# Macaron block on one core: value products over quads of row blocks, and one query-key-value product a step later

### What does this kernel compute?

```python
x = x + 0.5 * ffn(layernorm(x))
h = layernorm(x)
q, k, v = h @ Wq, h @ Wk, h @ Wv                  # per head, 1024 x 128
q, k = rmsnorm(q, q_rms_w), rmsnorm(k, k_rms_w)
scores = q @ k.T / sqrt(128) - slope[head] * dist  # causal
attn = softmax(scores)                             # 1024 x 1024, lower triangle
y = rmsnorm(attn @ v, subln_w)
x = x + concat(y) @ Wproj
x = x + 0.5 * ffn(layernorm(x))
```

### What was edited?

The value products go by quads of four row blocks: up to 512 columns a matmul, 12 blocks and 36 matmuls a head, into one PSUM bank for both halves of y. The first quad's products stand at steps 5 and 6 of the head, the second's at steps 0 to 3 of the next body; at steps 4 and 7 there are none. The squares of y are summed and turned into factors half by half, at steps 3 and 6. The last qkv product (token block 7) moves from step 3 to step 4, with its eviction; the copy of v to its high part moves from step 4 to 5, and the second half of y is evicted at step 4, not 2. All query and key transposes now use one bank. The storage of some small tiles is shared.

```diff
+        def qkv_rows(attention, t):
+            first = (2 * t,) if t < HB else ()
+            second = {HB - 1: (), HB: (TB - 1,)}.get(t) if attention else None
+            return first, ((2 * t + 1,) if t < HB else ()) if second is None else second
...
-            def values(i, par, u, part, has_next=True):
...
-                blocks = 2 * u + 2
-                for s in range(part * (u + 1), (part + 1) * (u + 1)):
...
+            def values(i, par, quad, blocks_):
+                if blocks_[0] == 0:
+                    if quad == 0:
+                        pe.wait_ge(s_vlo, i + 1)
+                        need(pe, s_ylo, 2 * i)
+                    else:
+                        pe.wait_ge(s_ylo, 2 * i + 1)
+                last_row = HB * quad + HB - 1
+                pe.wait_ge(s_ptlo, NCH * i + FIRST[last_row] + blocks_[-1] // HB + 1)
+                for block in blocks_:
+                    hi, first = quad_part(pT_hi, quad, block)
+                    lo, first = quad_part(pT_lo, quad, block)
+                    for m, (a, b) in enumerate(((v_hi, hi), (v_hi, lo), (v_lo, hi))):
+                        last = pe.matmul(ps[:, Y_BANK, first:], a[:, par, block, :], b,
...
# TensorE, in the body of a head
+                    if prev and att and t == 6:
+                        sum_squares(i - 1, 1, False, xuse(i, QA) + 1 if nxt else xuse(i, QB) + 1)
...
-                    if prev and t < 2:
-                        values(i - 1, 1 - par, 3, t)
-                    if att and t > 1:
-                        values(i, par, (t - 2) // 2, t % 2, nxt)
+                    if prev and att and t < HB:
+                        values(i - 1, 1 - par, 1, range(2 * t, 2 * t + 2))
...
+                    if att and t in (HB + 1, HB + 2):
+                        values(i, par, 0, range(2 * (t - HB - 1), 2 * (t - HB)))
...
# VectorE, ahead of bias_and_min(n, 0) and qk_sum(n, 1) of step 6
-                    if prev and att and t == 3:
-                        y_norm(i - 1, 1 - par, 0, (0, 1), False)
+                    if prev and att and t in (3, 6):
+                        y_norm(i - 1, 1 - par, int(t == 6), False)
...
# ScalarE, at the end of the step
-                    if prev and att and t == 3:
-                        y_rsqrt(i - 1, 0, slice(0, TB))
...
+                    if prev and t in ((3, 6) if att else (2, 3)):
+                        y_rsqrt(i - 1, int(t != (3 if att else 2)))
```

More of the change, by code:

```diff
@@ L86, in macaron_kernel @@
         stage_a = srow[:, HB * C:].bitcast(BF16)[:, 0:CC * J].rearrange("p (c j) -> p c j", c=CC)
-        PAIR_AT = [8, 0, 8, 0]
-        pT_hi = sb("pT_hi", [P, 14, 2 * P], F32R)
-        pT_lo = sb("pT_lo", [P, 14, 2 * P], F32R)
+        DIAG = 3 * HB + 1
+        QUAD_AT = [0, DIAG + HB * HB]
+        RECT_AT = DIAG
+        PT_CELLS = 2 * DIAG + HB * HB
+        pT_hi = sb("pT_hi", [P, PT_CELLS, P], F32R)
+        pT_lo = sb("pT_lo", [P, PT_CELLS, P], F32R)
+        UNUSED = pT_hi[:, QUAD_AT[0] + 10:QUAD_AT[0] + 12, :].rearrange("p a t -> p (a t)")
         qkv = sb("qkv", [P, TB, 3 * D])
@@ L123, in macaron_kernel @@
         cw_col = sb("cw_col", [P, P])
-        cw_row = sb("cw_row", [TB * E, P])
+        router_rows = qkv[:, :, :].rearrange("p b d -> p (b d)")[:, 20 * P:]
+        cw_row = router_rows[0:TB * E, 3 * P:4 * P]
         cw_dram = nc.dram_tensor("cw_dram", (2, E, T), F32, kind="Internal").ap()
@@ L141, in macaron_kernel @@
         HRING = 4
-        hT_hi, hT_lo = (t[:, 0:2 * HRING, :].rearrange("p a t -> p (a t)").rearrange("p (r t) -> p r t", t=BANK)
+        hT_hi, hT_lo = (t[:, RECT_AT:RECT_AT + HB * HB, :].rearrange("p a t -> p (a t)").rearrange("p (r t) -> p r t", t=BANK)
                         for t in (pT_hi, pT_lo))
@@ L168, in macaron_kernel @@
         gw = sb("gw", [P, CC, E])
-        gw2 = sb("gw2", [P, CC, P], F32R)
+        gw2 = UNUSED.rearrange("p (c k) -> p c k", c=CC)
         gb = sb("gb", [P, TB * E])
         lower = sb("lower", [P, E, E])
-        R = {n: sb("r_" + n, [P, TB * E]) for n in
-             ("z", "a", "u", "w", "lw", "d", "i", "rd", "v", "sp", "L", "mn", "s", "b")}
+        R = {n: (ysqT, router_rows)[k // 8][:, k % 8 * TB * E:(k % 8 + 1) * TB * E] for k, n in enumerate(
+            ("z", "a", "u", "w", "lw", "d", "i", "rd", "v", "sp", "L", "mn", "s", "b"))}
         R |= {"rank": R["d"], "cw": R["w"]}
@@ L178, in macaron_kernel, with y_sums @@
         PT_BANK, M_BANK = 2, 4
-        Y_BANK = (7, 6)
-        X_BANK = (6, 7)
+        Y_BANK = 6
+        X_BANK = (7, 6)
         A_BANKS, B_BANKS, G_BANK, ACC_BANK = (0, 1, 4), (2, 3, 5), 6, 6
         scores = ps[:, 0:2, :].rearrange("p a t -> p (a t)")
-        def y_sums(last_head, halves):
-            cells = slice(halves[0] * HB * CELLS, (halves[-1] + 1) * HB * CELLS)
-            return ps[:, halves[0] if last_head else X_BANK[0], cells]
+        def y_sums(last_head, half):
+            return ps[:, half if last_head else X_BANK[0], half * HB * CELLS:(half + 1) * HB * CELLS]
         s_x = [sem(f"s_x{i}") for i in range(2)]
@@ L246, in xuse, with row_part, quad_part @@
             return 2 + 4 * i + pos
-        def pair_part(pT, t, b0, nb):
-            at = PAIR_AT[t // 2] + b0
-            return pT[:, at:at + nb, (t % 2) * P:(t % 2 + 1) * P]
+        def row_part(pT, t, b0, nb):
+            if t >= HB and b0 == 0:
+                return pT[:, RECT_AT:RECT_AT + HB * HB, :].rearrange("p (s t) d -> p s t d", t=HB)[:, :, t - HB, :]
+            at = QUAD_AT[t // HB] + t % HB
+            return pT[:, at:at + 3 * (nb - 1) + 1:3, :]
+        def quad_part(pT, quad, block):
+            first = max(0, block - quad * HB)
+            at = RECT_AT + HB * block if block < quad * HB else QUAD_AT[quad] + HB * first
+            return pT[:, at:at + HB - first, :].rearrange("p a t -> p (a t)"), first * P
         def chunk_bank(t, c, nb):
@@ L645, in pt_hi @@
                     act.wait_ge(s_pt, ch + 1)
-                    act.activation(pair_part(pT_hi, t, b0, nb), chunk_bank(t, c, nb), ACT.Copy).then_inc(s_pthi, 1)
+                    act.activation(row_part(pT_hi, t, b0, nb), chunk_bank(t, c, nb), ACT.Copy).then_inc(s_pthi, 1)
             def x_hi(use, half, dst, scale):
@@ L664, in y_hi, with y_rsqrt @@
                 need(act, s_fold, 2 * (h - 1) + half + 1)
-                act.activation(ysq[:, half_columns(half)], ps[:, Y_BANK[half], :], ACT.Square).then_inc(s_ysq, 1)
+                act.activation(ysq[:, half_columns(half)], ps[:, Y_BANK, :], ACT.Square).then_inc(s_ysq, 1)
                 need(act, s_pj, 4 * (h - 1) + 2 * half + 2)
-                act.activation(yT_hi[:, half_columns(half)], ps[:, Y_BANK[half], :], ACT.Copy, scale=y_scale[:, :])\
+                act.activation(yT_hi[:, half_columns(half)], ps[:, Y_BANK, :], ACT.Copy, scale=y_scale[:, :])\
                     .then_inc(s_yhi, 1)
-            def y_rsqrt(h, part, blocks):
-                act.wait_ge(s_yt, h + part + 1)
+            def y_rsqrt(h, half):
+                blocks = half_blocks(half)
+                act.wait_ge(s_yt, 2 * h + half + 1)
                 act.activation(y_ln[:, blocks], y_t[:, blocks], ACT.Ln).then_inc(s_yln, 1)
-                act.wait_ge(s_yln, h + part + 1)
+                act.wait_ge(s_yln, 2 * h + half + 1)
                 act.activation(y_f[:, blocks], y_ln[:, blocks], ACT.Exp, scale=-0.5).then_inc(s_yf, 1)
@@ L689, in body @@
                         pt_hi(i, t)
-                    if prev and t == 2:
+                    if prev and not att and t == 2:
                         y_hi(i - 1, 1)
-                    if nxt and t < HB:
-                        qkv_row(n, 2 * t)
+                    if nxt:
+                        for tb in qkv_rows(att, t)[0]:
+                            qkv_row(n, tb)
+                        if t == HB:
+                            for tb in qkv_rows(att, t)[1]:
+                                qkv_row(n, tb)
+                    if prev and att and t == HB:
+                        y_hi(i - 1, 1)
                     if att and t < 2:
                         dst, pos, scale = ((kT_hi, KB, k_scale), (qT_hi, QB, q_scale))[t]
-                        x_hi(xuse(i, pos), 1, half_of(dst, par, 1), scale)
+                        x_hi(xuse(i, pos), 0, half_of(dst, par, 1), scale)
                     if nxt and t in qk_steps(att):
@@ L701, in body @@
                         split_w(i + 2, par, it + 1)
-                    if nxt and t == 4:
+                    if nxt and t == (5 if att else 4):
                         act.wait_ge(s_row, TB * (n + 1))
@@ L709, in body @@
                     if nxt and t < HB:
-                        qkv_row(n, 2 * t + 1)
+                        for tb in qkv_rows(att, t)[1]:
+                            qkv_row(n, tb)
                     if nxt and t == 7:
@@ L723, in body @@
                         qk_rsqrt(n, 0)
-                    if prev and att and t == 3:
```

(102 more changed lines are left out.)

### What did one profiled run look like?

How to read it: one execution, slowest core, us unless ns; L and a number is a source line. 1 busy time by engine, 2 the same in 40 slices (tenths; PEclk the granted TensorE clock), 3 DMA queues, 4 the chain that set the end, 5 groups by cost and what they waited for, 6 DMA issues and landing times.

```text
span 707.2 us, 13641 instructions
## 1 busy us (share of the span) xinstructions
PE 663.2 (94%) x4468; PEld 620.4 (88%) x4468; DVE 518.8 (73%) x1218; ACT 461.0 (65%) x1024; POOL 311.1 (44%) x192
## 2 busy tenths in 40 slices
PE   3889987999999999999999999999999998589997
PEld 2678876989999999999999999999999997568886
DVE  6855663567787967878697787868778798866654
ACT  6444744677786776877677786867778676444442
POOL 3286525345353543635344354534544430204661
PEclk9999997999999999999999999999999999989999
DMA  6282000000010000000000000000000000106500
GB/s 199 80 247 85 1 1 22 2 23 8 24 31 9 24 7 22 7 30 22 7 22 7 22 20 17 22 7 22 7 0 7 8 1 1 48 0 193 137 31 30
DMA packets 18319, 25.78 MB, mean 36 GB/s; under 512 B 2704, under 2 KB 10096, under 8 KB 18288
## 3 DMA queue, kind: packets, MB, share of 16 engines
q1 hardware_dynamic: 18288, 25.38, 12.1%
HBM read 24.26 MB, written 1.11 MB: 36 GB/s over the span
## 4 chain that ended last, share of the span: by engine, by line
PE 80%; DVE 8%; ACT 5%; issue 3%; POOL 1%; DMA 1%; DVEq 0%; SPq 0%; ACTq 0%; POOLq 0%
PE ps L1164 19%; PE ps L1196 14%; PE ps L1145 13%; PE ps L1079 10%; PE ps L1174 8%; PE ps L1112 6%; PE ps L1234 5%; PE ps L1215 4%; PE ps L1058 1%; DVE bn L755 1%; DVE pT_lo L930 1%; DVE x L986 1%; ACT srow L633 1%; DVE srow L771 1%; DMA qT_hi<-cw_dram 1%
## 5 line engine op out<-in xcount | busy, mean ns | idle before, releaser
L930 DVE TENSOR_TENSOR pT_lo<-ps,pT_hi 128x512 fp32r<-128x512 f32 (+1 forms) x192 | 101.8, 551 | 67.9 <-ACT pT_hi L646 67.9
L462 POOL TENSOR_TENSOR sq<-qkv 128x1024 f32<-128x1024 f32 x32 | 60.7, 1897 | 156.9 <-ACT qkv L640 156.9
L640 ACT ACTIVATE qkv<-ps 128x384 f32<-128x384 f32 x128 | 62.4, 489 | 89.1 <-PE ps L1164 87.2
L1145 PE MATMUL ps<-kT,qT_hi 128*128 128x512 f32 (+3 forms) x384 | 109.3, 366 | 5.2 <-DVE qT_lo L935 3.2
L633 ACT ACTIVATE srow<-srow,neg_max 128x128 f32<-128x128 f32 (+7 forms) x128 | 99.1, 774 | 20.3 <-DVE neg_max L919 19.5
L919 DVE CUSTOM_DVE_ANT_0 srow<-ps,alibi 128x128 f32<-128x128 f32 (+7 forms) x128 | 96.3, 753 | 4.8 <-issue 4.8
L468 POOL TENSOR_TENSOR qkv<-qkv,qk_r 128x1024 f32<-128x1024 f32 x32 | 60.7, 1898 | 75.5 <-ACT qk_r L660 75.5
L646 ACT ACTIVATE pT_hi<-ps 128x512 fp32r<-128x512 f32 (+1 forms) x192 | 86.0, 482 | 9.7 <-PE ps L1174 9.2
L1196 PE MATMUL ps<-pT_hi,v_hi 128*128 128x256 f32 x320 | 90.0, 281 | 1.5 <-DVE pT_lo L930 1.5
L1164 PE MATMUL ps<-w_hi,xT_hi 128*128 128x384 f32 x256 | 89.5, 349 | 1.4 <-DVE xT_lo L779 1.4
L1196 PE MATMUL ps<-pT_lo,v_hi 128*128 128x256 f32 x320 | 89.9, 281 | 0.0
(11 more groups left out here) (149 smaller groups left out, 1705.3 us busy)
## 6 DMA issues: line engine op xcount, KB each, us to landing
raw<-w_qkv SPq DMA_DIRECT2D x16, 384.0 KB, 3.0
raw<-w_proj SPq DMA_DIRECT2D x16, 128.0 KB, 2.0
qT_hi<-cw_dram SPq DMA_DIRECT2D x8, 256.0 KB, 5.9
qT_lo<-cw_dram SPq DMA_DIRECT2D x8, 224.0 KB, 4.2
raw<-w_down SPq DMA_DIRECT2D x2, 768.0 KB, 6.7
x<-x_in SPq DMA_DIRECT2D x2, 512.0 KB, 4.1
qT_lo<-cw_dram SPq DMA_DIRECT2D x8, 128.0 KB, 3.9
qT_lo<-cw_dram SPq DMA_DIRECT2D x4, 256.0 KB, 3.9
```

The lines of the kernel that those rows point to most:

```text
L462: pool.tensor_tensor(sq[:, :, :], qk, qk, ALU.mult).then_inc(s_sq, 1)
L640: act.activation(qkv[:, tb, :], ps[:, M_BANK + tb % 2, 0:3 * D], ACT.Copy).then_inc(s_row, 1)
L930: dve.tensor_tensor(pair_part(pT_lo, t, b0, nb), chunk_bank(t, c, nb), pair_part(pT_hi, t, b0, nb).bitcast(F32), ALU.subtract).then_inc(s_ ...
L1145: last = pe.matmul(out_, a[:, par, q], b[:, par, k], start=n == 0, stop=n == 2)
```

### How fast was the old version?

| | |
|---|---|
| median of three runs | 712.32 us |
| the profiled execution | 708.93 us, span 707.2 us |
| TensorE busy (PE) | 663.2 us, 94% |
| VectorE (DVE) | 518.8 us, 73% |
| ScalarE (ACT) | 461.0 us, 65% |
| GpSimd (POOL) | 311.1 us, 44% |
| chain that ended last | PE 80%, DVE 8%, ACT 5% |

### What happened to the run time?

Slower: a run takes 8.1% more time than it did.

The changed kernel takes 769.07 us, the median of four runs (767.21 to 770.55), against 711.58 us for the kernel before beside it: ratio 1.0809, interval 1.0779 to 1.0839. The forecast said slower, by some 13 us; it is 57.5 us.

What follows compares the result with a forecast made beforehand. TensorE was taken to bound the heads, with VectorE as tight from step 6's transposes to the next key transposes. Matmul savings against moved value work netted +0.5 to +1.3 us per head, +7 to +19 us in all: 725 us, range 708 to 736.

Steps and rivals of the forecast that it cites:

- That TensorE can't go as fast as its work allows: Step 6's transposes to next key transposes: TensorE would need about 6.3 us, but VectorE's order and GpSimd's normalisation prevent it.
- the stretch stays at about 7.5 to 7.9 us: Step 6's transposes to next key transposes, 7.61 us before: hardly changes despite losing value products, with new factor operations added.
- some 1.0 us of value work has moved into the other steps, which TensorE bounds: Value products leaving the stretch after step 6's transposes add some 1.0 us per head to the other steps.
- The sum itself: Net per head of stretch, moved value work and matmul saving: +0.5 to +1.3 us, over 14 or 15 heads +7 to +19 us.
- the matmuls save 0.3 to 0.6 us per head: Value products: 60 matmuls become 36 that sum to 6.4 to 6.6 us, saving 5 to 9 us in all.
- The way to the other side: VectorE and ScalarE run far enough ahead to hide their chain; about 706 us; chance of faster by over 0.3% 0.17.

### Why the direction was right and the size wrong

- **The main cause: value products left the steps that other engines pace, and were added to steps that TensorE paces.** A quad of row blocks can't be multiplied whole before the probabilities of its fourth block are there, so all products of the second quad come after step 7, in steps 0 to 3 of the next head. By the starts in the two traces, steps 0 to 3 hold 4.8 us of value products instead of 3.6, and steps 4 to 7 hold 1.9 instead of 3.5. In the old kernel, with nothing changed but that 2.1 us of value products a head stand in the next head's steps 0 and 1 and no longer in steps 6 and 7, the time rose from 710.99 to 742.09 us: the stretch that TensorE bounds, from step 0's key transposes to step 4, grew by 2.16 us a head, and the one that lost the products, from step 6 to the next key transposes, shrank by 0.20. The quads alone, with y's second half, the qkv product and the factors back at their old places, took 740.23 us, so 29 of the 57.5 us stay with the quads. That kernel keeps the one PSUM bank for y, the one for the transposes and the shared storage, and no run takes these by themselves; in a head of its trace TensorE waits for the probabilities' low part, the maxima and the exponentials (0.2 to 0.4 us each), and for neither of these banks.
- **The second cause: y's second half is evicted at step 4 instead of step 2.** With that half's work back at step 2, and its products at steps 0 and 1 for it, the kernel took 747.98 us instead of 769.07. VectorE's 2.0 us for it had stood ahead of step 5's probabilities, and ScalarE's two operations of 1.3 us ahead of the key, at the head of 12 us in which VectorE had no gap. The rest, some 8 us, is the second set of factors (745.40 us with it, 740.23 without) and the late qkv product, with the sums' place. These parts depend on what else stands in the kernel: putting that product alone back gave 8.7 us (760.33 us), but with y early, it and the sums' place together gave 2.6.
- **That TensorE can't go as fast as its work allows, from step 6's transposes to the next key transposes, was right.** With 2.1 us of matmuls taken out, that stretch of the old kernel went from 7.61 to 7.41 us and no lower, with VectorE busy for 7.17 of them.
- **The step that failed: "the stretch stays at about 7.5 to 7.9 us", from step 6's transposes to the next key transposes.** It measured 9.31 us. The forecast counted the new factors, 0.7 us, as the only load added to VectorE there. The change also moves an eviction, a transpose and a reduction of VectorE from step 2 to step 4; their 2.0 us were left out of the sum. With them back at step 2 the stretch measured 7.80 us, inside the forecast.
- **A second step failed: "some 1.0 us of value work has moved into the other steps, which TensorE bounds".** The amount was right: steps 0 to 3 got 1.2 us of value products more, and steps 4 and 5 hold 0.15 us less. But steps 0 to 5 took 2.15 us more a head. Steps 4 and 5 are not TensorE's alone: they went from 7.53 to 9.42 us, of which the late qkv product, moved there from step 3, is only 1.05, and TensorE waited 0.79 us in them for VectorE. Even with y's half, the qkv product and the factors at their old places, TensorE waited for VectorE at step 5, and steps 4 and 5 took 8.57 us; so that kernel's 740.23 us lie above the stated range of 708 to 736 too.
- **The sum itself is slightly off.** A stretch of 7.5 to 7.9 us instead of 7.61, with 1.0 us added elsewhere, makes 0.9 to 1.3 us a head and not 0.5 to 1.3; the traces show 3.85.
- **That the matmuls save 0.3 to 0.6 us per head was right:** by their starts the value products of a head take 6.7 us instead of 7.1. It doesn't show in the time, since TensorE waits for more than it saves.
- **The way to the other side, other engines running ahead to hide their chain, did not come.** They didn't take what lay behind an operation that waits. The Trainium skill's page "PSUM — Partial Sum Buffer", section "Engine vs sequencer instructions", calls the queues of ScalarE, VectorE and GpSimd strict FIFO. The trace agrees: the last value product of y's second half began at 340.53 us, but ScalarE, idle for 1.07 us, took up y only at 344.28, behind the eviction of the qkv product of step 4; and the key, whose transposes began at 343.69, was evicted only at 345.33, behind the two operations on y. In the kernel before it was evicted 0.63 us after they began (383.52 and 384.15).
- **Not a cause: the new wait for the query's low half ahead of the projections of step 6.** With it behind them the kernel took 767.06 us, with the same period per head.

### What carries over to other kernels?

A kernel whose TensorE is busy 94% of the time can still have stretches in which another engine sets the pace and TensorE's work is filling; work taken out of such a stretch saves next to nothing (0.20 us for 2.1 us here), and put where TensorE sets the pace it costs its full time (2.16 us). Before matmuls are made wider, ask when the last operand of the wide product is there, and which steps lose their filling for it. And read a moved eviction as load on the engine that runs it, at the place it moves to: add up the busy time of every engine stretch by stretch, not only of the one that bounds the kernel.

### What did the runs show of the hardware?

Wide matmuls were hardly cheaper than narrow ones in a steady stream: 512 columns take 0.23 us from start to start (330.64 and 330.87 us in the trace after) and 256 take 0.12 (394.25 and 394.37 in the trace before), at a granted clock of 1.00, so two narrow ones cost some 0.01 us more than a wide one. The Trainium skill's page "TensorE: Matmul & The Clock Gate", section "Back-to-back issue gap", gives N/2.4 + 2.5 ns for a single gap, by which 512 columns would take some 216 ns, an estimate from that page; the trace's 230 ns lie above it. The same section gives about 131 ns as the sustained distance at 512 columns; the trace does not agree, and the measurement decides.

VectorE's factor operations took 157 ns on blocks of 32 by 4 and 159 ns on 32 by 8: half the block saved nothing, so two sets of factors cost twice one.
